# Row sums of four attention blocks added up on GpSimd, and sixteen weight chunks kept on chip between their two passes

**Trace summary.** How to read it: one execution, slowest core, us unless ns; L and a number is a source line. 1 busy time by engine, 2 the same in 40 slices (tenths; PEclk the granted TensorE clock), 3 DMA queues, 4 the chain that set the end, 5 groups by cost and what they waited for, 6 DMA issues and landing times.

```text
span 1761.8 us, 23514 instructions; the slowest of 8 cores (1752.8 to 1761.8 us)
## 1 busy us (share of the span) xinstructions
PE 1713.3 (97%) x7812; PEld 870.3 (49%) x7812; DVE 1084.1 (62%) x1906; ACT 459.6 (26%) x604; POOL 182.0 (10%) x202
## 2 busy tenths in 40 slices
PE   6999999998899999999999999999999999999997
PEld 4766676663344444444444444444444444444443
DVE  2588777746666666655555656666666666666642
ACT  2377787774411111111111111111111111111110
POOL 1000399014300000000000000000000000000000
PEclk9999999999999999999999999999999999999999
DMA  9999899976622222222222322222222222222112
GB/s 297 314 290 278 235 290 281 281 219 181 172 66 54 60 55 54 55 55 54 55 55 63 65 63 61 55 55 54 55 55 63 58 55 56 59 55 55 42 36 60
DMA packets 204885, 196.56 MB, mean 112 GB/s; under 512 B 170336, under 2 KB 170336, under 8 KB 203744
## 3 DMA queue, kind: packets, MB, share of 16 engines
q1 hardware_dynamic: 202896, 176.71, 37.4%
q0 software_dynamic: 1872, 18.35, 3.3%
HBM read 136.32 MB, written 16.78 MB: 87 GB/s over the span
## 4 chain that ended last, share of the span: by engine, by line
PE 82%; DVE 7%; issue 4%; DMA 3%; POOL 2%; SPq 1%; ACT 1%; DVEq 0%; POOLq 0%; ACTq 0%
PE ps_y L889 25%; PE ps_a L912 21%; PE ps_a L905 20%; PE ps_m L741 3%; PE ps_a L853 3%; PE ps_a L855 2%; PE ps_y L836 2%; PE ps_y L830 2%; POOL wst L370 1%; DVE h L565 1%; DMA xb<-x 1%; PE ps_a L802 1%; DVE xb L504 1%; PE ps_a L812 1%; DMA xts<-xT 1%
## 5 line engine op out<-in xcount | busy, mean ns | idle before, releaser
L905 PE MATMUL ps_a<-wg,xq 128*128 128x512 fp8e4 x2048 | 485.9, 380 | 9.7 <-DMA xq<-xf 7.6
L912 PE MATMUL ps_a<-wu,xq 128*128 128x512 fp8e4 x2048 | 485.6, 380 | 6.4 <-DVE h L565 5.4
L722 ACT ACTIVATE sg<-ps_a,sgu 128x512 f32<-128x512 f32 x256 | 175.7, 687 | 1088.2 <-PE ps_a L905 1078.4
L889 PE MATMUL ps_y<-wd,hqT 128*128 128x512 fp8e4 x2048 | 447.2, 379 | 3.5 <-DVE xb L551 3.5
L565 DVE TENSOR_TENSOR h<-sg,ps_a 128x512 f32<-128x512 f32 x256 | 175.3, 685 | 422.5 <-PE ps_a L912 400.7
L912 PEld LDWEIGHTS ps_a<-wu,xq 128*128 128x128 f16 x2048 | 199.6, 98 | 252.8 <-issue 19.5
L905 PEld LDWEIGHTS ps_a<-wg,xq 128*128 128x128 f16 x2048 | 198.1, 98 | 253.9 <-issue 21.6
L889 PEld LDWEIGHTS ps_y<-wd,hqT 128*128 128x128 f16 x2048 | 200.2, 98 | 245.6 <-issue 4.4
L440 DVE TENSOR_REDUCE mpar<-ps_m 128x1 f32<-128x512 f32 x256 | 170.9, 687 | 83.5 <-PE ps_m L741 81.6
L568 DVE TENSOR_REDUCE hmx<-h 128x1 f32<-128x512 f32 x256 | 175.7, 686 | 27.5 <-DVE h L565 1.4
L364 POOL TENSOR_TENSOR rst<-vep,mhalf 128x1 f32<-128x1 f32 x64 | 35.1, 548 | 1335.3 <-DVE vep L498 1335.3
(11 more groups left out here) (84 smaller groups left out, 968.3 us busy)
## 6 DMA issues: line engine op xcount, KB each, us to landing
wst<-wgT SPq DMA_DIRECT2D x64, 512.0 KB, 6.8
wst<-wuT SPq DMA_DIRECT2D x64, 512.0 KB, 6.3
wst<-wdT SPq DMA_DIRECT2D x64, 512.0 KB, 6.2
xb<-x SPq DMA_DIRECT2D x32, 512.0 KB, 3.9
out<-xb SPq DMA_DIRECT2D x32, 512.0 KB, 2.6
xts<-xT POOLq DMA_DIRECT2D x7, 2048.0 KB, 19.1
xts<-xT POOLq DMA_DIRECT2D x4, 512.0 KB, 12.4
wqkv<-w_qkv POOLq DMA_DIRECT2D x1, 1536.0 KB, 9.7
```

The source lines that it names most:

```text
L722: s.activation(sg[:, k % 2, :], ps_a[:, k % 2, :], ACTF.Silu, bias=0.0, scale=sgu[:, t % 4, 0:1]).then_inc(sm["sil"], 1)
L889: i = pe.matmul(ps_y[:, hf_, :], hqT[:, t % 2, oc, :], wd8[:, oc, hf_ * 512:(hf_ + 1) * 512], start=(oc == 0), stop=(oc == NOC - 1))
L905: i = pe.matmul(ps_a[:, k % 2, :], xq[:, t % 2, ic, :], wg8[:, ic, ob * 512:(ob + 1) * 512], start=(ic == 0), stop=(ic == NHC - 1))
L912: i = pe.matmul(ps_a[:, 2 + k % 2, :], xq[:, t % 2, ic, :], wu8[:, ic, ob * 512:(ob + 1) * 512], start=(ic == 0), stop=(ic == NHC - 1))
```

**Starting point.**

- time, median of 3 runs: 1763.61 us (1762.67 to 1765.2)
- profiled execution, its own time: 1763.32 us
- span of the slowest core (core 4): 1761.8 us
- spans of the eight cores: 1752.8 to 1761.8 us, granted clock 0.994 to 0.997
- PE busy / DVE / ACT / POOL: 97% / 62% / 26% / 10%
- attention, first to last sum matmul: 81.2 to 385.3 us

**Reference program.**

```python
scores = jnp.einsum('bqd,bkd->bqk', q, k) * scale
A = jax.nn.softmax(scores, axis=-1)
h = jnp.einsum('bqk,bkd->bqd', A, v) * mask
x = _layernorm(x + jnp.einsum('bsd,dh->bsh', h, w_o))

def _weight_quant(w):
    scale = 1.0 / jnp.clip(jnp.mean(jnp.abs(w)), 1e-05)
    return jnp.clip(jnp.round(w * scale), -1.0, 1.0) / scale
def _act_quant(x):
    scale = 127.0 / jnp.clip(jnp.max(jnp.abs(x), axis=-1, keepdims=True), 1e-05)
    return jnp.clip(jnp.round(x * scale), -128.0, 127.0) / scale
def _bitlinear(x, w):
    return jnp.einsum('bsi,oi->bso', _act_quant(x), _weight_quant(w))

gate = jax.nn.silu(_bitlinear(x, w_gate))
x = _layernorm(x + _bitlinear(gate * _bitlinear(x, w_up), w_down))
```

**Modification.** In attention blocks 0 to 3 (`SUMP`) the matmuls with the column of ones and the copy of their row are left out. GpSimd adds the `pt` buffers of a block, 128x1024 float32 at a time, into `acc`: 15 additions per block, each behind the one before. A `pt` buffer of such a block is free when both the matmul with v and the addition have read it. At the end 8 matmuls of one column reduce `acc` over the partitions.

Chunks 48 to 63, the last of the first pass over gate and up, go to 16 buffers of their own (`keep`, where the input lay during the projections) and stay there. The second pass takes the same 16 first (chunks 64 to 79) without a load: GpSimd shifts them from `keep` into a staging buffer. The order of the chunks is changed so that these are the same ones. In the first pass over gate and up three of five chunks go to ScalarE rather than every second, in that over down every third.

161 chunks are spread over attention: 17, 17, 17, 15, 23, 23, 23, 26 per block.

```diff
@@ -36,14 +36,18 @@
 NX = 6
 LAG = 2
 
-N_LAST = 162
+SUMP = (0, 1, 2, 3)
+N_LAST = 161
 
 
 CH = []
 for _w in (0, 1):
     for _r in range(NHC):
-        for _c in range(4):
+        for _c in (1, 2, 3):
             CH.append((1, _w, _r, _c))
+for _w in (0, 1):
+    for _r in range(NHC):
+        CH.append((1, _w, _r, 0))
 for _c in range(4):
     for _w in (0, 1):
         for _r in range(NHC):
@@ -56,18 +60,20 @@
 ABS_COL = {}
 ON_ACT = {}
 QUANT = [(0, 0)]
+SUMS = []
 FREE = {}
 _cv = _ca = _cq = _cw = 0
 for _i, (_p, _w, _r, _c) in enumerate(CH):
     if _p == 1:
-        ABS_COL[_i] = _cv + _ca
-        ON_ACT[_i] = _i % 2 == 1
+        ABS_COL[_i] = 32 * _w + (_r if _w == 2 else 4 * _r + _c)
+        ON_ACT[_i] = _i % 5 in (1, 3, 4) if _w < 2 else _i % 3 == 1
         if ON_ACT[_i]:
             _ca += 1
             FREE[_i] = ("waa", _ca)
         else:
             _cv += 1
             FREE[_i] = ("wav", _cv)
+        SUMS.append((_cv, _ca))
     else:
         _k = len(QUANT) - 1
         ON_ACT[_i] = _k % 3 != 2 or _i >= N_LAST
@@ -83,26 +89,37 @@
 ND1 = 160
 
 
+
+KEPT = range(NGU1 - 16, NGU1)
+MOVED = range(NGU1, NGU1 + 16)
+
 SLOT, USE, PREV = [], [], []
 _cnt, _last = [0] * NST, [None] * NST
 for _i in range(NCH):
-    _s = _i % NST if _i < ND1 else _i % NSTL
+    if _i in KEPT:
+        SLOT.append(None)
+        PREV.append(None)
+        USE.append(0)
+        continue
+    _s = (_i if _i < NGU1 else _i - 16) % NST if _i < ND1 else _i % NSTL
     if ND1 <= _i < NSTM:
         _s = (0, 9, 1, 10, 2, 11, 3, 12, 4)[_i % 9]
     SLOT.append(_s)
     PREV.append(_last[_s])
-    _cnt[_s] += 1
+    if _i not in MOVED:
+        _cnt[_s] += 1
     USE.append(_cnt[_s])
     _last[_s] = _i
 
 
 
+ATT_TWO = [(7,)] * 4 + [(1, 3, 5, 7, 9, 11, 13)] * 3 + [range(14)]
 ATT_CH = {}
 SUM_AT, SC_AT = [], []
 _n, _wait = 0, 0
 for _b in range(NQB):
     for _j in range(16):
-        k = 2 if _j in (1, 4, 7, 10, 13) else 1
+        k = 2 if _j in ATT_TWO[_b] else 1
         for _e in (NGU1, ND1):
             if _n < _e:
                 k = min(k, _e - _n)
@@ -130,14 +147,33 @@
 assert _n == NCH
 
 
+HEV_Q, HEV_S = [], []
+_n = 0
+for _b in range(NQB):
+    HEV_Q.append(_n + 1)
+    _n += 1 if _b in SUMP else 2
+    HEV_S.append(_n)
+SA = []
+_n = 0
+for _b in range(NQB):
+    for _j in range(16):
+        if _b in SUMP:
+            SA.append(_n + max(_j, 1))
+        else:
+            SA.append(_n)
+    if _b in SUMP:
+        _n += 15
+
+
 MX_AT = [2, 2, 3, 2, 2, 3, 2, 2, 3, 2, 2, 3, 2, 2, 0, 0]
 
 SEMS = ["idn", "cst", "zr", "ldw", "ldo", "ldm", 
         "pq", "pk", "pv", "pvt", "eq", "ek", "ev", "evt",
-        "mx", "mxr", "mcol", "mrow", "ss", "pexp", "av", "hev", "wob",
+        "mx", "mxr", "mcol", "mrow", "ss", "pexp", "av", "sa", "hev", "wob",
         "wav", "waa", "wacc", "wsc", "wy", "wz", "wq", "wqv", "vst",
         "ve", "pw", "xf", "gd", "sil", "ud", "hm", "hf", "yd", "z2", "ov"]
 SEMS += ["wl%d" % i for i in range(NST)]
+SEMS += ["kl%d" % i for i in range(16)]
 SEMS += ["ldx%d" % i for i in range(NXT)]
 SEMS += ["lx%d" % i for i in range(4)]
 SEMS += ["xl%d" % i for i in range(NX)]
@@ -183,6 +219,9 @@
               [P, 1024], F32) for i in range(NST)]
     wof = at("wof", 184, [P, D], F32)
     wqkv = at("wqkv", 188, [P, NHC, 3 * DH], F32R)
+    keep = [at("keep%d" % i, 4 * i, [P, 1024], F32) for i in range(16)]
+    acc = at("acc", 188, [P, 2, 2, 512], F32)
+    junk = at("junk", 180, [P, 2, 1024], F16)
     vt = at("vt", 200, [P, 512], F32R)
     rsrow = at("rsrow", 202, [1, 512], F32)
 
@@ -265,11 +304,18 @@
 
         def w_load(i):
             _, w, r, c = CH[i]
+            src = wsrc[w][r * P:(r + 1) * P, c * 1024:(c + 1) * 1024]
+            if i in MOVED:
+                return
+            if i in KEPT:
+                sy.wait_ge(sm["pv"], NQB)
+                sy.dma_start(out=keep[i - KEPT[0]][:], in_=src
+                             ).then_inc(sm["kl%d" % (i - KEPT[0])], 16)
+                return
             if PREV[i] is not None:
                 sem, n = FREE[PREV[i]]
                 sy.wait_ge(sm[sem], n)
-            sy.dma_start(out=wst[SLOT[i]][:],
-                         in_=wsrc[w][r * P:(r + 1) * P, c * 1024:(c + 1) * 1024]
+            sy.dma_start(out=wst[SLOT[i]][:], in_=src
                          ).then_inc(sm["wl%d" % SLOT[i]], 16)
 
         def turn_x(t):
@@ -366,8 +412,14 @@
         def w_shift(i):
 
             _, w, r, c = CH[i]
-            gp.wait_ge(sm["wl%d" % SLOT[i]], 16 * USE[i])
-            gp.tensor_scalar(wst[SLOT[i]][:], wst[SLOT[i]][:], wscal[:, w:w + 1], MAGIC,
+            src = wst[SLOT[i]]
+            if i in MOVED:
+                src = keep[i - MOVED[0]]
+                sem, n = FREE[PREV[i]]
+                gp.wait_ge(sm[sem], n)
+            else:
+                gp.wait_ge(sm["wl%d" % SLOT[i]], 16 * USE[i])
+            gp.tensor_scalar(wst[SLOT[i]][:], src[:], wscal[:, w:w + 1], MAGIC,
                              ALU.mult, ALU.add).then_inc(sm["wy"], 1)
             n_y[0] += 1
             if not ON_ACT[i]:
@@ -375,16 +427,29 @@
                 gp.wait_ge(sm["wy"], n_y[0])
                 gp.tensor_scalar(wst[SLOT[i]][:], wst[SLOT[i]][:], MAGIC + 1.0,
                                  MAGIC - 1.0, ALU.min, ALU.max).then_inc(sm["wz"], 1)
+
+        def row_sums(g):
+
+            gp.wait_ge(sm["pexp"], g + 1)
+            a = acc[:, g // 16 % 2, :, :]
+            if g % 16 > 1:
+                gp.wait_ge(sm["sa"], SA[g - 1])
+            gp.tensor_tensor(a, a if g % 16 > 1 else pt[:, (g - 1) % 3, :, :].bitcast(F32),
+                             pt[:, g % 3, :, :].bitcast(F32), ALU.add
+                             ).then_inc(sm["sa"], 1)
 
         n_y = [0]
         for sb in range(NXT, NQB):
             gp.wait_ge(sm["pv"], sb - NXT + 1)
             xt_load(sb)
         gp.wait_ge(sm["idn"], 3)
-        gp.wait_ge(sm["wsc"], 1)
         for b in range(NQB):
             for j in range(16):
+                if b in SUMP and j > 0:
+                    row_sums(16 * b + j)
                 for i in ATT_CH[(b, j)]:
+                    if i == NGU1:
+                        gp.wait_ge(sm["wsc"], 1)
                     if i == ND1:
                         gp.wait_ge(sm["wsc"], 2)
                     if CH[i][0] == 2:
@@ -464,14 +529,19 @@
                                 saturate=False).then_inc(sm["wqv"], 1)
                 return
             k = ABS_COL[i]
-            v.wait_ge(sm["wl%d" % SLOT[i]], 16 * USE[i])
-            v.tensor_reduce(wpar[:, k:k + 1], wst[SLOT[i]][:], AX.X, ALU.add,
+            src = wst[SLOT[i]] if i not in KEPT else keep[i - KEPT[0]]
+            if i in KEPT:
+                v.wait_ge(sm["kl%d" % (i - KEPT[0])], 16)
+            else:
+                v.wait_ge(sm["wl%d" % SLOT[i]], 16 * USE[i])
+            v.tensor_reduce(wpar[:, k:k + 1], src[:], AX.X, ALU.add,
                             apply_absolute_value=True).then_inc(sm["wav"], 1)
 
         def w_sum(lo, hi):
 
-            v.wait_ge(sm["wav"], (hi - (64 if hi > 64 else 0)) // 2)
-            v.wait_ge(sm["waa"], (hi - (64 if hi > 64 else 0)) // 2)
+            n_v, n_a = SUMS[hi - 1 if hi == NGU1 else hi - 65]
+            v.wait_ge(sm["wav"], n_v)
+            v.wait_ge(sm["waa"], n_a)
             a, b = (0, 2) if hi == NGU1 else (2, 3)
             v.tensor_reduce(wacc[:, a:b],
                             wpar[:, 32 * a:32 * b].rearrange("p (w k) -> p w k", k=32),
@@ -654,6 +724,15 @@
             p, w, r, c = CH[i]
             if p == 1 and ON_ACT[i]:
                 k = ABS_COL[i]
+                if i in KEPT:
+
+                    n = FREE[i][1]
+                    s.wait_ge(sm["kl%d" % (i - KEPT[0])], 16)
+                    s.wait_ge(sm["waa"], n - 2)
+                    s.activation(junk[:, n % 2, :], keep[i - KEPT[0]][:], ACTF.Abs,
+                                 bias=0.0, scale=1.0, accum_out=wpar[:, k:k + 1]
+                                 ).then_inc(sm["waa"], 1)
+                    return
                 s.wait_ge(sm["wl%d" % SLOT[i]], 16 * USE[i])
                 s.activation(wst[SLOT[i]][:], wst[SLOT[i]][:], ACTF.Abs,
                              bias=0.0, scale=1.0, accum_out=wpar[:, k:k + 1]
@@ -687,7 +766,8 @@
 
             s.wait_ge(sm["av"], 16 * (b + 1))
             s.copy(qt[:, b * 512:(b + 1) * 512], ps_y[:, 0, :]).then_inc(sm["hev"], 1)
-            s.copy(rsrow[:], ps_y[0:1, 1, :]).then_inc(sm["hev"], 1)
+            if b not in SUMP:
+                s.copy(rsrow[:], ps_y[0:1, 1, :]).then_inc(sm["hev"], 1)
 
         for sb in range(NQB):
             sl = slice(sb * 512, (sb + 1) * 512)
@@ -705,6 +785,8 @@
                 g = 16 * b + j
                 if g >= 3:
                     s.wait_ge(sm["av"], g - 2)
+                    if (g - 3) // 16 in SUMP:
+                        s.wait_ge(sm["sa"], SA[g - 3])
                 s.wait_ge(sm["ss"], g + 1)
```

(24 more changed lines are left out.)

**After the run.** The kernel now needs 1.0% more time.

The changed kernel took 1782.59 us (median of 4 runs, 1782.18 to 1783.13) beside 1764.4 us for the kernel before: ratio 1.0102, 95% interval 1.0089 to 1.0114. It is slower by 18 us, and the forecast of 1756 us, range 1740 to 1770, missed in direction and in size. The profiled execution itself took 1782.18 us, its slowest core (core 1) has a span of 1780.6 us.

A forecast was written before the change was run, and what follows sets the result against it. TensorE paces attention before; GpSimd then limits blocks 0 to 3 at 36 us, and late loads end attention near 380 us, before 385.3. Of 5 to 12 us gained it took 7.5: 1756 us, 8 in 10 between 1740 and 1770.

The forecast's parts named there:

- TensorE sets the pace, and 32 matmuls less leave a block of 31.7 us: Attention blocks 0 to 3: without the sum matmuls, 29 us of TensorE go and a block takes 31.7 us, not 39.
- An addition takes 2.4 us, twice the operation with one input: GpSimd, per 1024 elements: 1.2 us with one large input, estimated at 2.4 us with two.
- GpSimd becomes the limit with 36 us per block, and four blocks give back 12 us: Blocks with sums on GpSimd: additions need 36 us against TensorE's 31.7, so 12 us come back instead of 29.
- Block 4 begins near 225 us: Start of attention block 4: 81 us plus 144 us for the blocks of 36 us before it.
- After chunk 63, the last of the first pass over gate and up, the loads pause, and 81 loads from block 4 on set the end of attention, at about 380 us: DMA idles until early block 4; 81 loads run from 229 to 376 us, some four steps follow, attention ends near 380.
- the sum for short additions: Case of additions taking 1.2 us: DMA ends attention near 367 us, kernel about 1743 us.
- The feed-forward part is unchanged: Feed-forward part, after attention: no change in its time.
- The strongest way to slower: GpSimd additions of 2.9 us or more, waits included: block 43.5 us instead of 39, kernel 1776 us; slower overall 0.25.

**Why the prediction was wrong.**

**Main cause of the slower time.** The feed-forward weights are prepared beside attention in chunks; in the second pass over them GpSimd shifts a chunk before ScalarE or VectorE writes it as fp8. Where the additions on GpSimd (blocks 0 to 3) meet these shifts (from step 14 of block 3), ScalarE waits for a shift that stands behind additions still due (7.54 us, then 3.76 us), and the exponentials wait behind ScalarE. TensorE stops, from 230 to 240 us it starts 8 matmuls where the kernel before started 46, and its clock is granted at half afterwards. Block 3 takes 48.5 us instead of 40.1, block 4 42.5 instead of 39.3. With the sums of block 3 put back on TensorE and nothing else altered, these blocks take 39.7 and 39.1 us, attention ends 12.2 us earlier, and the kernel takes 1768.0 us instead of 1782.6. That is 14.6 of the 18.2 us; the other 3.6 are what the second cause costs, less what the sums of blocks 0 to 2 give back. The additions still due are not all of it: with additions of half the length GpSimd was not behind and waited for the exponentials, and still ScalarE waited 2.69 us for a shift in each of steps 14 and 15, and block 3 took 40.3 us after 33.9 for block 2. How much of block 4's part is clock and how much waiting was not separated.

**Second cause.** The distribution, 66 chunks in blocks 0 to 3 and 95 in blocks 4 to 7 instead of 81 and 81. Alone, on the kernel before, it took 1768.7 us against 1764.0 (ratio 1.0025, 1.0014 to 1.0036); block 7 took 36.3 us instead of 32.0, and tiles 0 to 2 of the feed-forward part 115.2 instead of 111.5. A chunk load takes about 1.8 us of full DMA (80 of them took 142 us with the kept chunks and no sums on GpSimd). By an estimate from that, blocks 4 to 7, 147 to 150 us without stalls, allow some 82 loads, and 13 buffers filled ahead make 95: no slack is left. The last chunks of the first pass land 27 us into block 7 (before: 10.8), VectorE is late with their sums, and TensorE waits for the total in step 14: 1.9 us with the distribution alone, 2.6 with the kept chunks too. Beside it TensorE waits 1.7 and 1.5 us for exponentials in block 7; what is left of that block's loss was not followed up. Giving VectorE two of three of these sums costs another 2.4 us: with every second one on ScalarE again attention ended at 389.6 us and not 392.0.

Now the steps of the prediction.

- *TensorE sets the pace, and 32 matmuls less leave a block of 31.7 us.* Borne out to 1.5 to 2.2 us. With additions of half the length, 1.29 us, blocks 0 to 2 took 33.7, 33.2 and 33.9 us instead of 37.6, 39.6 and 39.2.
- *An addition takes 2.4 us, twice the operation with one input.* Right: 2.39 us. The Trainium skill, GPSIMD Engine Reference, section 3.1, states 4497 ns for an addition of 2048 float32 elements. Half of that, 2.25 us, is an estimate from the page for the 1024 elements here, and the trace's 2.39 us is 6% above it.
- *GpSimd becomes the limit with 36 us per block, and four blocks give back 12 us.* Right in the mechanism, too large in the size. The sum put the time between two additions at nothing; they follow each other every 2.54 us, 0.15 us apart, so 15 of them make 38.1 us and a block takes 37.9. Three blocks gave back 4.5 us (1.5, 1.7 and 1.3) instead of 9, and the fourth gave nothing back. Done alone in blocks 0 to 2 of the kernel before, the sums on GpSimd made attention end 3.0 us earlier (1762.3 us, ratio 0.9974, 0.9945 to 1.0003).
- *Block 4 begins near 225 us.* This is the step that failed worst. It multiplied the length of a block by four and took no account of GpSimd's other work in block 3. Block 4 began at 241 us, and 12 of these 16 us lie in block 3 (48.5 us instead of 36). Only the additions had been priced, not the shifts in the same queue, and not what happens to an engine that waits for the slower queue's next item while that queue is behind.
- *After chunk 63, the last of the first pass over gate and up, the loads pause, and 81 loads from block 4 on set the end of attention, at about 380 us.* The sum itself is off: 81 loads end at 376 us by it, and four steps behind them are 8 us in block 7 (32.0/16 each), as the sum for short additions counts them (367 us), so its own terms give 384. The pause was there (DMA share 0.00 from 200 to 240 us with the kept chunks and no sums on GpSimd) and was no cause. With all chunks loaded twice, and so 209 GB/s in that stretch, the last first-pass chunk of the down weights landed 27.6 us into block 7, with the pause 26.6 us. Blocks 4 to 7 lack DMA time either way, since only 13 buffers hold loads made ahead. The loads took what the sum gives them, 145 us for 80 of them in the changed kernel (147 for 81 by the sum), but they began at 245 us and not 229. And the sum missed what follows the landing: block 7 took 38.3 us instead of 32.0, and attention ended at 401.6, 12 us behind the last landing and not 4.
- *The feed-forward part is unchanged.* Wrong by 4.3 us, all in tiles 0 to 2. The distribution alone shows 3.7 us of it. By the traces 3.0 us of that is TensorE waiting for the transposed activations `xq`: 6.6 us in these tiles instead of 3.6 (medians of the cores). What makes them land later is open.
- *The strongest way to slower: additions of 2.9 us, 1776 us.* The direction was the right one to fear, its cause was not. The additions took 2.39 us, 2.54 with the waits between them, and blocks 0 to 2 were faster, not slower.

Waits of TensorE from 384 to 490 us (us in total, times, longest), with the kept chunks and no sums on GpSimd, show the end of the second cause (this is the slowest core; there the first row was 7.6 us before):

```profile
PE ps_a L1001 <- DMA xq<-xf: 9.2, 1, 9.2
PE ps_a L1008 <- DVE h L635: 4.3, 2, 3.4
PE ps_m L858 <- DVE wacc L546: 2.6, 1, 2.6
```

The last row is the matmul that adds up the down weights' absolute values; the kernel before has no such wait, its total was ready 24.6 us into block 7, here 31.5 us.

**What to carry to other kernels.**

When work moves to the slowest engine, ask what else stands in that engine's queue and who waits for it: an item that another engine needs at once is served only after the whole backlog, and if that other engine feeds the backlog, both stop. An average price per block shows none of this; go through the one step where the two kinds of work meet, and follow the order there, since it can make a chain of waits even when nothing is overdue (a wait of 2.69 us per step with additions of half the length). And fewer bytes give nothing where they go missing in a stretch that had DMA time to spare; count loads per stretch against the DMA time of that stretch, plus what the buffers can hold ahead.

**What the hardware showed that was not expected.**

- A chain of dependent additions on GpSimd has a pitch of 2.54 us at 2.39 us each, 0.15 us per hand-over through a semaphore. The shift and the clamp that waits for it show the same: 0.16 us between them. At half the width, 512 elements, an addition takes 1.29 us, so by an estimate about 0.2 us of either is fixed (2 x 1.29 - 2.39).
- TensorE's granted clock can fall after short waits, but needn't. In the changed kernel TensorE was busy 8.86 of the 10 us from 190 to 200 us, and in the next 10 us, busy throughout, its clock was 0.83, which is a spell at 1.2 GHz among 2.4 GHz. With the sums of block 3 back on TensorE it was busy 8.65 us in the same stretch, and the next 10 us had the full clock, 1.00. So a pace set by a slower engine can cost TensorE some speed even where it looks nearly busy; what decides it, these runs don't show.
